# Moving the measurement epilogue of three quarters from VectorE to ScalarE and GpSimd

### What does this kernel compute?

```python
sup_r = jnp.einsum('bijd,bjd->bd', f, R)
sup_i = jnp.einsum('bijd,bjd->bd', f, I)
norm = jnp.sqrt(jnp.sum(sup_r ** 2 + sup_i ** 2, axis=-1, keepdims=True) + 1e-08)
sup_r = sup_r / norm
sup_i = sup_i / norm
mr = sup_r @ meas_Mr.T - sup_i @ meas_Mi.T
mi = sup_r @ meas_Mi.T + sup_i @ meas_Mr.T
amp = jnp.sqrt(mr ** 2 + mi ** 2)
out = jax.nn.gelu(_ln(amp @ post_W.T + post_b, post_g, post_be), approximate=False)
```

### What does the change do?

For the first three quarters, ScalarE copies all three measured banks to a buffer in SBUF; GpSimd makes real and imaginary part, the floor, the sum, and the Newton step (with one product split off, four operations for VectorE's three). The squares and reciprocal roots stay on ScalarE, the last quarter stays on VectorE. In the list, a quarter's "square" and "amp" now follow its "evac" directly, "post" 0 stands before the last transposes, and quarter 0's layernorm and Gelu stand before the last quarter's "evac".

```diff
-    steps += [("meas", 0), ("evac", 0), ("cosines", u + 1), ("meas", 1), ("supT", u), ("evac", 1), ("square", 0), ("form", last, 0),
-              ("super", u + 1), ("meas", 2), ("supT", u + 1), ("form", last, 1), ("amp", 0), ("evac", 2), ("square", 1), ("amp", 1),
-              ("meas", last), ("square", 2), ("amp", 2), ("moments", u), ("moments", u + 1), ("norm", last), ("evac", last), ("square", last)]
-    steps += [("post", 0), ("pos", 0), ("amp", last), ("post", 1), ("pos", 1), ("norml", 0), ("out", 0), ("norml", 1), ("out", 1)]
-    return steps + [("post", 2), ("pos", 2), ("norml", 2), ("post", 3), ("pos", 3), ("out", 2), ("norml", 3), ("out", 3)]
+    steps += [("meas", 0), ("evac", 0), ("square", 0), ("amp", 0), ("cosines", u + 1), ("meas", 1), ("supT", u), ("evac", 1), ("square", 1), ("amp", 1),
+              ("super", u + 1), ("meas", 2), ("post", 0), ("supT", u + 1), ("form", last, 0), ("form", last, 1), ("evac", 2), ("square", 2), ("amp", 2),
+              ("meas", last), ("moments", u), ("moments", u + 1), ("norm", last), ("pos", 0), ("norml", 0), ("out", 0)]
+    steps += [("evac", last), ("square", last), ("post", 1), ("amp", last), ("pos", 1), ("post", 2), ("norml", 1), ("pos", 2), ("norml", 2)]
+    return steps + [("post", last), ("out", 1), ("out", 2), ("pos", last), ("norml", last), ("out", last)]
...
+        raw_m = [R1[:, 1536 * bt:1536 * (bt + 1)].rearrange("p (q f) -> p q f", q=3) for bt in range(BT - 1)]
...
# ScalarE
+                if s == "evac" and a[0] < BT - 1:
...
+                    for q in range(3):
+                        full(act, ("meas", *a, q))
+                        act.activation(raw_m[a[0]][:, q], bank(("meas", *a, q)), ACT.Copy).then_inc(sem("meas_read"), 1)
...
# GpSimd
+                if s == "evac" and a[0] < BT - 1:
+                    (bt,) = a
+                    pool.wait_ge(sem("meas_read"), 3 * (bt + 1))
+                    pool.tensor_tensor(MRI(bt)[:, 0], raw_m[bt][:, 2], raw_m[bt][:, 1], ALU.subtract).then_inc(sem("mri_ready"), 1)
+                    pool.tensor_tensor(MRI(bt)[:, 1], raw_m[bt][:, 2], raw_m[bt][:, 0], ALU.add).then_inc(sem("mri_ready"), 1)
+                if s == "square" and a[0] < BT - 1:
+                    (bt,) = a
+                    pool.wait_ge(sem("amp_a"), 2 * bt + 1)
+                    pool.tensor_scalar(msq(bt)[:, 0], msq(bt)[:, 0], TINY, None, ALU.max).then_inc(sem("m2_floor"), 1)
+                    pool.wait_ge(sem("m2_floor"), bt + 1)
+                    pool.tensor_tensor(X[bt][:, 0:512], msq(bt)[:, 0], msq(bt)[:, 1], ALU.add).then_inc(sem("m2_ready"), 1)
+                if s == "amp" and a[0] < BT - 1:
+                    (bt,) = a
+                    m2, my, amp = X[bt][:, 0:512], X[bt][:, 512:1024], X[bt][:, 1024:1536]
+                    pool.wait_ge(sem("amp_a"), 2 * bt + 2)
+                    pool.tensor_tensor(m2, m2, my, ALU.mult).then_inc(sem("amp_p"), 1)
+                    pool.wait_ge(sem("amp_p"), 3 * bt + 1)
+                    pool.tensor_tensor(my, my, m2, ALU.mult).then_inc(sem("amp_p"), 1)
+                    pool.wait_ge(sem("amp_p"), 3 * bt + 2)
+                    pool.tensor_scalar(my, my, -0.5, 1.5, ALU.mult, ALU.add).then_inc(sem("amp_p"), 1)
+                    pool.wait_ge(sem("amp_p"), 3 * bt + 3)
+                    pool.tensor_tensor(amp, my, m2, ALU.mult).then_inc(sem("amp_ready"), 1)
```

More of the change, by code:

```diff
@@ L166, in tiles_of @@
         return [(("attn", *a, et, r), "ai_ready" if r else "ar_ready", 1) for et in range(KD) for r in range(2)]
+    if s == "meas" and a[0] < BT - 1:
+        return [((s, *a, q), "meas_read", 1) for q in range(3)]
     if s == "inter" or s == "meas":
@@ L232, in build @@
     for st in steps:
-        if st[0] in ("inter", "evac"):
+        if st[0] == "inter" or st == ("evac", BT - 1):
             common_at[st] = len(common_at)
@@ L437, in measured @@
         def measured(eng, bt):
-            eng.wait_ge(sem("r_ready"), common_at[("evac", bt)] + 1)
-            eng.wait_ge(sem("i_ready"), common_at[("evac", bt)] + 1)
+            if bt < BT - 1:
+                eng.wait_ge(sem("mri_ready"), 2 * (bt + 1))
+            else:
+                eng.wait_ge(sem("r_ready"), common_at[("evac", bt)] + 1)
+                eng.wait_ge(sem("i_ready"), common_at[("evac", bt)] + 1)
+        raw_m = [R1[:, 1536 * bt:1536 * (bt + 1)].rearrange("p (q f) -> p q f", q=3) for bt in range(BT - 1)]
         def values_out(eng):
@@ L761, in _ @@
                     pe.wait_ge(sem("in_wp"), 16)
-                    pe.wait_ge(sem("amp_ready"), bt + 1)
+                    if bt < BT - 1:
+                        pe.wait_ge(sem("amp_ready"), bt + 1)
+                    else:
+                        pe.wait_ge(sem("last_amp"), 1)
                     begin(key)
@@ L894, in _ @@
                             act.activation(A[:, r, et, :], bank(key), ACT.Identity, bias=bias("boi" if r else "bor", et)).then_inc(sem("ai_ready" if r else "ar_ready"), 1)
-                if s == "inter" or s == "evac":
+                if s == "evac" and a[0] < BT - 1:
+                    if a[0] == 0:
+                        full(act, ("inter", BT - 1, *quarter(BT - 1)[-1], 2))
+                    for q in range(3):
+                        full(act, ("meas", *a, q))
+                        act.activation(raw_m[a[0]][:, q], bank(("meas", *a, q)), ACT.Copy).then_inc(sem("meas_read"), 1)
+                elif s == "inter" or s == "evac":
                     key = (*st, 2) if s == "inter" else ("meas", *a, 2)
@@ L940, in _ @@
                     act.activation(msq(bt), MRI(bt), ACT.Square).then_inc(sem("amp_a"), 1)
-                    act.wait_ge(sem("m2_ready"), bt + 1)
+                    if bt < BT - 1:
+                        act.wait_ge(sem("m2_ready"), bt + 1)
+                    else:
+                        act.wait_ge(sem("last_m2"), 1)
                     act.activation(X[bt][:, 512:1024], X[bt][:, 0:512], ACT.Abs_reciprocal_sqrt).then_inc(sem("amp_a"), 1)
@@ L1163, in _ @@
                         dve.tensor_tensor(A[:, 2, two_, :], A[:, 0, two_, :], A[:, 1, two_, :], ALU.add).then_inc(sem("as_ready"), 1)
-                if s == "inter" or s == "evac":
+                if s == "inter" or st == ("evac", BT - 1):
                     i = common_at[st]
@@ L1255, in _ @@
                     step(refine(rnorm[:, bt:bt + 1], x, y_, "norm_v", t), "norm_v")
-                if s == "square":
+                if st == ("square", BT - 1):
                     (bt,) = a
                     dve.wait_ge(sem("amp_a"), 2 * bt + 1)
-                    dve.scalar_tensor_tensor(X[bt][:, 0:512], msq(bt)[:, 0], TINY, msq(bt)[:, 1], ALU.max, ALU.add).then_inc(sem("m2_ready"), 1)
-                if s == "amp":
+                    dve.scalar_tensor_tensor(X[bt][:, 0:512], msq(bt)[:, 0], TINY, msq(bt)[:, 1], ALU.max, ALU.add).then_inc(sem("last_m2"), 1)
+                if st == ("amp", BT - 1):
                     (bt,) = a
                     m2, my, amp = X[bt][:, 0:512], X[bt][:, 512:1024], X[bt][:, 1024:1536]
-                    dve.wait_ge(sem("m2_ready"), bt + 1)
+                    dve.wait_ge(sem("last_m2"), 1)
                     dve.wait_ge(sem("amp_a"), 2 * bt + 2)
@@ L1266, in _ @@
                     step(dve.scalar_tensor_tensor(my, my, -0.5, m2, ALU.mult, ALU.mult), "amp_v")
-                    dve.scalar_tensor_tensor(amp, my, 1.5, m2, ALU.add, ALU.mult).then_inc(sem("amp_ready"), 1)
+                    dve.scalar_tensor_tensor(amp, my, 1.5, m2, ALU.add, ALU.mult).then_inc(sem("last_amp"), 1)
                 if s == "pos":
```

### Where does the old version spend its time?

The page is one execution under the profiler, slowest core; times in us unless marked ns, Lnnn a source line. Parts: engine busy times, 40 slices in busy tenths (PEclk is TensorE's granted clock), DMA queues, the critical chain, the costliest instruction groups (busy, mean ns, idle before and its releaser), DMA issues. The chain is left out here.

```text
span 732.2 us, 10154 instructions
## 1 busy us (share of the span) xinstructions
PE 686.2 (94%) x4280; PEld 534.5 (73%) x4280; DVE 418.1 (57%) x605; ACT 241.2 (33%) x345; POOL 130.6 (18%) x93
## 2 busy tenths in 40 slices
PE   6989999999999989988999999999989998999693
PEld 5768887878888877778946874687468746899571
DVE  4743352551123646594600298739873987398886
ACT  3561110211144746445311312431243124313323
POOL 1540050320257585606000000000000000000000
PEclk9999999999999999999999999999999999999897
DMA  7465246650033099960063610361047103810001
GB/s 259 146 252 196 99 172 230 199 241 20 1 115 117 36 265 220 230 173 2 9 280 104 241 58 1 123 222 58 0 170 333 57 1 119 316 82 1 1 1 58
DMA packets 19406, 95.34 MB, mean 130 GB/s; under 512 B 2320, under 2 KB 2576, under 8 KB 12832
## 3 DMA queue, kind: packets, MB, share of 16 engines
q1 hardware_dynamic: 16032, 82.61, 33.5%
q10 hardware_dynamic: 3328, 12.08, 4.1%
HBM read 74.74 MB, written 19.94 MB: 129 GB/s over the span
## 5 line engine op out<-in xcount | busy, mean ns | idle before, releaser
L555 PE MATMUL bank<-R_split 128*128 128x512 f32 x1008 | 232.4, 391 | 6.2 <-issue 3.3
L555 PEld LDWEIGHTS bank<-R_split 128*128 128x128 f32 x1008 | 188.2, 188 | 48.6 <-issue 9.6
L733 PE MATMUL bank<-R 128*128 128x256 f32 x768 | 168.6, 380 | 4.3 <-DVE R L1163 4.3
L733 PEld LDWEIGHTS bank<-R 128*128 128x128 f32 x768 | 144.7, 190 | 26.9 <-issue 6.2
L714 PE MATMUL bank<-R,ring 64*128 64x512 f32 x512 | 111.0, 591 | 0.0
L714 PEld LDWEIGHTS bank<-R,ring 64*128 64x128 f32 x512 | 49.2, 187 | 59.5 <-issue 59.4
L1301 POOL TENSOR_TENSOR R_split<-ring,R_split 128x1024 fp32r<-128x1024 f32 x17 | 43.5, 2580 | 121.8 <-ACT R_split L782 106.2
L1087 DVE COPY R<-bank 128x512 f32<-128x512 f32 x16 | 11.1, 692 | 62.0 <-PE bank L555 59.6
L927 ACT ACTIVATE R<-R,stc 128x256 f32<-128x256 f32 x32 | 16.6, 589 | 68.6 <-DVE R L1213 68.6
L904 ACT ACTIVATE sq<-bank 128x512 f32<-128x512 f32 x20 | 11.7, 587 | 76.3 <-PE bank L733 76.3
L1117 DVE TENSOR_REDUCE ring<-sq 128x16 f32<-128x256 f32 x32 | 13.5, 420 | 38.9 <-POOL sq L1317 38.9
(11 more groups left out here) (153 smaller groups left out, 789.6 us busy)
## 6 DMA issues: line engine op xcount, KB each, us to landing
R<-weight_sums SPq DMA_DIRECT2D x22, 1024.0 KB, 5.1
R<-in_wint SPq DMA_DIRECT2D x21, 1024.0 KB, 4.9
weight_sums<-R SPq DMA_DIRECT2D x20, 512.0 KB, 3.4
values<-R ACTq DMA_DIRECT2D x16, 512.0 KB, 2.6
R<-values SPq DMA_DIRECT2D x8, 1024.0 KB, 15.7
ring<-in_w2r SPq DMA_DIRECT2D x2, 1024.0 KB, 6.7
ring<-in_wv SPq DMA_DIRECT2D x2, 1024.0 KB, 7.5
ring<-in_w2i SPq DMA_DIRECT2D x2, 1024.0 KB, 7.4
```

The costliest lines, as they stand in the source:

```text
L555: mm = pe.matmul(dst, lhs[x], rhs[y], start=start and n == 0, stop=stop and n == 2)
L733: mm = pe.matmul(bank(key)[:, n * EC:(n + 1) * EC], A[:, q, k, at:at + P], wp_[place][:, n, k, :], start=k == 0 and n == 0, stop=k == KD - ...
```

### How fast was the old version?

| what | us |
|---|---|
| median of 3 runs (lowest, highest) | 736.37 (733.97, 736.85) |
| profiled execution | 734.02 |
| its span | 732.2 |
| PE busy, VectorE busy, ScalarE busy, GpSimd busy in it | 686.2, 418.1, 241.2, 130.6 |
| ScalarE in a quarter's amplitude: square of 128x1024 (L940), reciprocal root of 128x512 (L942) | 1.05, 0.63 |
| ScalarE table load (L946, L950), three in the tail | 1.28 |
| VectorE on a 128x512 tile: L1178, L1179, L1259, L1265 to L1267 | 0.68 to 0.69 each |
| VectorE layernorm of a quarter: L1273 to L1278; L968 to L970, L1287, L1288 | about 1.8; about 2.1 |

### Did it help?

Change in run time: +1.4%.

| | before | after |
|---|---|---|
| median, us (lowest, highest; runs) | 735.37 (733.97, 736.85; 4) | 744.68 (743.57, 749.01; 4) |
| profiled execution, its span | 734.02, 732.2 | 744.07, 741.8 |
| last transposes start | 691.57 | 699.33 |
| last product | 693.43 to 705.96 | 701.20 to 713.60 |
| last copy out of a common product (ScalarE) | 706.05 | 718.02 |

The ratio of the mean times is 1.0137 with a 95% interval of [1.009, 1.0185]: slower by a little over 1%, clear of the noise, and above the range of the forecast. The last Gelu ends 9.6 us later.

The account below looks back on a forecast made before the run. VectorE was taken to set the end twice, by the last superposition and the layernorms; an earlier product, held up in ScalarE's list, left the last Gelu at 731.3 instead of 729.74, about 1.5 us longer: 737.8 us, range 734.0 to 742.0.

Parts of the forecast that it names:

- VectorE loses about 3.3 us of work ahead of the last transposes: Ahead of the last transposes, VectorE sheds two evacuations, one floor-and-sum and one form, about 3.3 us.
- Quarter 1's reciprocal root, near 690.5 us: Ahead of ScalarE's copy of the transposes, waiting for GpSimd; last product then starts near 691.3 instead of 693.43.
- The last product takes 11.05 us and ends near 702.5: On TensorE, with a shorter gap ahead: 11.05 instead of 12.53 us, ending some 3.5 us earlier.
- A GpSimd operation costs 1.5 us with its wait: GpSimd's 512-column operations: 1.4 us each, 1.5 with wait, estimated from 2580 ns for 1024 columns and 809 for 256.
- ScalarE's list holds the last copy behind quarter 2's root and quarter 0's Gelu: Root ends near 704.5, then norm, layernorm and Gelu; the last evacuation comes near 710.6 instead of 706.05.
- Quarter 0's layernorm, done early, about repays the later amplitude: In the tail: 3.9 us already done, against the last amplitude ending near 717.9 instead of 713.85.
- The way to the other side: Strongest counter-case: root comes near 702, quarter 0 is done before the last evacuation matters; no separate chance given.

### Why was the prediction wrong?

The main cause of the measured outcome: GpSimd's new operations read SBUF while VectorE computes the last quarter's superposition from two SBUF inputs, and each engine holds the other up. With nearly all of GpSimd's reads replaced by writes, in the same order and with the same waits, the kernel took 733.49 us instead of 744.68. With reading GpSimd operations added to the kernel before, which nobody waits for, it took 755.11 us instead of 735.58 (the kernel before, timed beside it).

- **VectorE loses about 3.3 us of work ahead of the last transposes.** True of the work: with the reads gone, the stretch from the start of VectorE's step at about 662 us to the end of the superposition was 26.50 us instead of 29.53, 3.0 less. But the forecast costed VectorE's remaining instructions as if GpSimd were idle. This step failed. The same instructions were busy 36.51 us beside GpSimd's reads and 25.85 us without them; the stretch took 36.96 us, and the last product started at 701.20 us, not near 691.3.
- **Quarter 1's reciprocal root, near 690.5 us, is what holds ScalarE's copy of the transposes.** It was not. The root, too, came late (it ended at 697.10 us), but the transposes started only at 699.33 us, and ScalarE then sat idle 3.35 us until TensorE had made them: VectorE's superposition was the later of the two. Output matmul 0 did fit into TensorE's gap, as forecast (685.67 to 689.34 us).
- **The last product takes 11.05 us and ends near 702.5.** It took 12.40 us and ended at 713.60. The forecast had a shorter gap ahead of the product; TensorE instead idled 9.99 us before the transposes. Its granted clock was 0.50 from 694 to 702 us, the lower of its two levels (1.2 GHz of 2.4), and 0.88 over the product; in the run with writes, where the gap was closed, the clock was 1.00 and the product took 10.96 us. This followed from the first step.
- **A GpSimd operation costs 1.5 us with its wait.** Alone, two inputs and 512 columns took 1.26 us, and from one start to the next 1.35; beside VectorE it was up to 2.8 us. The forecast drew its figure from the page's means, 2580 and 809 ns; the trace gives the medians of the same groups: they are 2406 and 734 ns, and the longest 3377 and 2210.
- **ScalarE's list holds the last copy behind quarter 2's root and quarter 0's Gelu.** The mechanism was right. The copy started 4.4 us after the product's end; the forecast had 8.1, as it had the product's end 11 us too early. From the root's end to the copy it was 8.3 us where the forecast had 6.1, and 6.3 with the reads gone: here too about 2 us went to small steps of VectorE's norm that waited beside GpSimd. The copy's late place cost less than it seems: with the last quarter's copy put ahead of quarter 0's layernorm, the kernel took 746.10 us, no better.
- **Quarter 0's layernorm, done early, about repays the later amplitude.** Right in kind: from the last copy to the last Gelu's end the forecast had 20.7 us, the trace 21.3, against 23.7 before. That gave back 2.4 of the 4.3 us by which the copy lagged further behind the product. So the sum closes: 7.6 us at the product's end, plus 4.3 at the copy, less 2.4 in the tail, is the measured 9.6.
- **The way to the other side: 734.5 us if GpSimd's one-input operations cost half of a two-input one and the hops are short.** Of the two one-input operations, alone, the product and sum with constants took 0.62 us, about half, but the maximum with a constant 1.49 us, more than the 1.26 of two inputs. With the reads gone the kernel took 733.49 us. So this division of work could gain a little (0.4%) if GpSimd and VectorE did not hold each other up; as that kernel leaves out most of GpSimd's work, this is a hint and not a price.

The trace of the kernel before already showed the effect, and this is how it could have been read. One source line of VectorE, one shape, twenty times, as the view of a line gives it (shortest, median, longest in ns):

```profile
L980 DVE TENSOR_TENSOR R<-R x20: 1212/1218/3423, 126.3 to 293.0; 128x1024 f32<-128x1024 f32 x20
```

and the timeline of the same kernel, where one of the long ones stands beside GpSimd:

```profile
153.51 2.35 DVE L980 TENSOR_TENSOR R<-R 128x1024 f32<-128x1024 f32 x2
...
158.94 4.56 DVE L980 TENSOR_TENSOR R<-R 128x1024 f32<-128x1024 f32 x2
159.47 6.28 POOL L1301 TENSOR_TENSOR R_split<-ring,R_split 128x1024 fp32r<-128x1024 f32 x2 [15.48 <-ACT R_split L782]
```

Two such instructions take 2.35 us with GpSimd idle and 4.56 us with it running. The spread of 1212 to 3423 ns was the warning that the mean of 1582 ns on the profile's page did not give.

The Trainium skill, "SBUF — State Buffer", section "Who interferes with whom", says that a VectorE instruction with two SBUF inputs contends with a GpSimd instruction that reads SBUF, not with one that only writes. This case's runs agree on both halves: a 128x1024 VectorE instruction with two SBUF inputs went from 1.23 to 2.17 us beside reads and stayed at 1.23 beside memsets.

### What carries over to other kernels?

Before moving elementwise work from VectorE to GpSimd, ask what VectorE runs at that moment: if both read SBUF and VectorE's instructions have two SBUF inputs, an operation moved can cost VectorE about 1 us, as it did here, more than the 0.6 to 0.7 us that it saved there. GpSimd is the better place where VectorE idles or reads PSUM. In a trace, compare shortest and longest of one line and shape before taking a mean as the price; and an engine that stands in the middle of a chain (here ScalarE) passes on a slow neighbour's delay to everything behind it in its list.

### What did the runs show of the hardware that was not expected?

- The hold does not shrink with the length of the VectorE instruction. A 128x1 one with two SBUF inputs waited out a whole GpSimd operation, while an instruction with a PSUM input and bn_stats with one input kept their lengths beside GpSimd. The timeline of the changed kernel:

```profile
709.85 1.26 POOL L1344 TENSOR_TENSOR ring<-ring 128x512 f32<-128x512 f32 x1 [0.74 <-ACT ring L963]
709.97 1.16 DVE L989 TENSOR_TENSOR small<-small 128x1 f32<-128x1 f32 x1 [5.88 <-ACT small L954]
711.16 0.16 DVE L990 SCALAR_TENSOR_TENSOR small<-small 128x1 f32<-128x1 f32 x1
711.19 1.27 POOL L1346 TENSOR_TENSOR ring<-ring 128x512 f32<-128x512 f32 x1
711.36 1.12 DVE L991 SCALAR_TENSOR_TENSOR rnorm<-small 128x1 f32<-128x1 f32 x1
712.51 0.75 DVE L1294 SCALAR_TENSOR_TENSOR R<-bank,rnorm,R 128x512 f32<-128x512 f32 x1
712.55 0.62 POOL L1348 TENSOR_SCALAR ring<-ring 128x512 f32<-128x512 f32 x1
713.25 1.27 POOL L1350 TENSOR_TENSOR ring<-ring 128x512 f32<-128x512 f32 x1
713.30 0.70 DVE L1297 BATCH_NORM_STATS2 small<-R 128x6 f32<-128x512 f32 x1
```

L989 ends at 711.13 us and L991 at 712.48, within 0.03 us of the ends of the GpSimd operations beside them (711.11 and 712.46); alone they take 0.16 us.

- One-input operations of GpSimd differ by kind. On the same 128x512 tile size, with no VectorE instruction of two SBUF inputs beside them, the maximum with a constant (L1337) took 1.49 us, the product and sum with constants (L1348, shown above) 0.62 us:

```profile
706.27 1.49 POOL L1337 TENSOR_SCALAR ring<-ring 128x512 f32<-128x512 f32 x1 [1.18 <-ACT ring L958]
```
